# Deformable sampling: one tile of three with two sums, and one corner added by GpSimd

### What is the reference?

```python
out = relu(frozen_bn(conv2d(x, w1)))                 # 1024 -> 256 channels, 64x64 pixels
offset = conv2d(out, w_off, pad=1, bias=b_off)       # 18 = 9 taps x (y, x)
# deform_conv3x3: for each tap k and pixel, four corners of the shifted position
val = gather(y0, x0) * (wy0 * wx0) + gather(y0, x1) * (wy0 * wx1) \
    + gather(y1, x0) * (wy1 * wx0) + gather(y1, x1) * (wy1 * wx1)
out = einsum('nckhw,ock->nohw', val, w2)             # 9 taps x 256 channels -> 256
...
out = relu(frozen_bn(conv2d(relu(frozen_bn(out)), w3)) + x)
# second block: 1x1, 3x3 and 1x1 grouped convolutions with masks, residual, relu
```

### Which lines change?

In a group of three tiles only tile 2 keeps two sums (before: tiles 0 and 2). Tile 0 has one sum, with one scaling and three multiply-adds. Of tile 1 the corners 0, 1 and 2 go into its one sum as before; corner 3 is scaled by ScalarE into a spare part of `val`, and GpSimd adds that to the sum of tile 1, behind the gather that refills the buffer of tile 1. TensorE waits for this add ahead of a group's first transposes. Groups of two tiles stay as they were.

```diff
-two_sums = lambda t: t % 2 == 0
+two_sums = lambda g, t: t == (2 if GROUPS[g][2] == 3 else 0)
+POOL_ADDS = [g for g in range(len(GROUPS)) if GROUPS[g][2] == 3]
+POOL_ADD_AT = {g: n + 1 for n, g in enumerate(POOL_ADDS)}
+SPARE = 1
 sum_of = lambda t, corner: t + (t + 1) // 2 + corner // 2

 def first_corners(g, part):
     tiles = PARTS[g][part]
-    return [(t, 0) for t in reversed(tiles)] + [(t, 2) for t in tiles if two_sums(t)]
+    extra = [(1, 3)] if 1 in tiles and g in POOL_ADD_AT else []
+    return [(t, 0) for t in reversed(tiles)] + extra + [(t, 2) for t in tiles if two_sums(g, t)]

 def other_corners(g, part):
     tiles = PARTS[g][part]
-    work = [[(t, 1, 0), (t, 3, 2)] if two_sums(t) else [(t, 1, 0), (t, 2, 0), (t, 3, 0)] for t in reversed(tiles)]
-    return [w[i] for i in range(3) for w in work if i < len(w)]
+    work = [[(t, 1, 0), (t, 3, 2)] if two_sums(g, t) else [(t, 1, 0), (t, 2, 0), (t, 3, 0)] for t in reversed(tiles)]
+    return [w[i] for i in range(3) for w in work if i < len(w) and not (g in POOL_ADD_AT and w[i] == (1, 3, 0))]
...
+            def add_spare(g):
+                total = val[:, g % 2, sum_of(1, 0), :]
+                nc.gpsimd.tensor_tensor(total, total, val[:, g % 2, SPARE, :], ALU.add).then_inc(pool_added, 1)
...
                     if n >= GS:
+                        of, tile = tile_of(n - GS)
+                        if tile == 1 and of in POOL_ADD_AT:
+                            pool.wait_ge(first_corner, FIRST_AT[of, 1, 3])
                         pool.wait_ge(fma, TILE_USED[n - GS])
...
                     ).then_inc(gathered[n % GS], 16)
+                    if n >= GS and tile == 1 and of in POOL_ADD_AT:
+                        add_spare(of)
...
                     if m == 0:
                         pe.wait_ge(fma, FMA_DONE[g][part])
+                        if part == 0 and g in POOL_ADD_AT:
+                            pe.wait_ge(pool_added, POOL_ADD_AT[g])
                     for t in tiles:
-                        sums = [0, 2] if two_sums(t) else [0]
+                        sums = [0, 2] if two_sums(g, t) else [0]
...
-                    nc.scalar.activation(val[0:parts, g % 2, sum_of(t, corner), :],
+                    nc.scalar.activation(val[0:parts, g % 2, SPARE if corner == 3 else sum_of(t, corner), :],
```

More of the change, by code:

```diff
@@ L264, in build_program @@
         fma = sem("fma")
+        pool_added = sem("pool_added")
         val_turned = sem("val_turned")
@@ L444, in _, with tile_of @@
             pool.sem_inc(pool_waits, 1)
+            def tile_of(n):
+                g = max(g for g in range(len(GROUPS)) if TILE0[g] <= n)
+                return g, n - TILE0[g]
+            def add_spare(g):
+                total = val[:, g % 2, sum_of(1, 0), :]
+                nc.gpsimd.tensor_tensor(total, total, val[:, g % 2, SPARE, :], ALU.add).then_inc(pool_added, 1)
             n = 0
```

### What did one profiled run look like?

The page is one execution under the profiler, slowest core; times in us unless marked ns, Lnnn a source line. Parts: engine busy times, 40 slices in busy tenths (PEclk is TensorE's granted clock), DMA queues, the critical chain, the costliest instruction groups (busy, mean ns, idle before and its releaser), DMA issues.

```text
span 457.3 us, 7814 instructions; the slowest of 8 cores (446.0 to 457.3 us)
## 1 busy us (share of the span) xinstructions
PE 416.0 (91%) x2745; PEld 327.8 (72%) x2745; DVE 335.9 (73%) x769; ACT 263.9 (58%) x584; POOL 157.7 (34%) x165
## 2 busy tenths in 40 slices
PE   2799979999986778789999999999999999999994
PEld 1677758787534667679877987689767986797662
DVE  1765625553155789789988999798898999899464
ACT  1464425554214445587756776667677686667344
POOL 1100000000054446655565665454545474540000
PEclk9899979999997988989999999999999999999998
DMA  7999998994559887999999899999989999992206
GB/s 161 334 322 294 303 241 267 293 289 141 152 180 312 271 259 233 341 291 315 309 277 310 272 293 302 344 290 300 327 250 324 270 243 287 293 317 91 104 2 209
DMA packets 48982, 119.01 MB, mean 260 GB/s; under 512 B 5260, under 2 KB 19980, under 8 KB 48942
## 3 DMA queue, kind: packets, MB, share of 16 engines
q0 software_dynamic: 22400, 81.27, 57.8%
q1 hardware_dynamic: 25566, 35.65, 25.4%
q10 hardware_dynamic: 976, 1.57, 1.4%
HBM read 101.44 MB, written 17.05 MB: 259 GB/s over the span
## 4 chain that ended last, share of the span: by engine, by line
PE 54%; DVE 15%; SPq 10%; DMA 8%; issue 5%; ACT 4%; another core or an unknown queue 2%; POOL 1%; ACTq 1%; DVEq 0%; POOLq 0%
PE psV L582 8%; DVE val L1074 7%; PE psD L601 6%; PE psR L665 6%; DMA corners<-corner_table,samples 5%; PE psD L603 5%; PE psD L602 5%; DMA corner_table<-pixels 3%; SPq L359 3%; PE psA L624 3%; PE psA L629 3%; PE psA L625 3%; PE psR L648 2%; DVE valT_lo L1081 2%; SPq L373 2%
## 5 line engine op out<-in xcount | busy, mean ns | idle before, releaser
L458 POOL DMA_INDIRECT corners<-corner_table,samples x153 | 152.6, 998 | 185.8 <-DVE val L1074 93.4
L1074 DVE SCALAR_TENSOR_TENSOR val<-corners,samples,val 128x256 f32<-128x256 f32 (+1 forms) x360 | 150.7, 478 | 12.4 <-ACT val L821 6.6
L821 ACT ACTIVATE val<-corners,samples 128x256 f32<-128x256 f32 (+1 forms) x252 | 111.0, 499 | 48.7 <-DMA corners<-corner_table,samples 38.8
L601 PE MATMUL psD<-valT_hi,w_hi 128*128 128x384 f32 (+2 forms) x216 | 79.3, 367 | 12.6 <-DVE valT_lo L1081 10.6
L582 PE MATMUL psV<-const_sb,val 128*128 128x128 f32 x504 | 76.8, 281 | 6.3 <-DVE val L1074 3.7
L834 ACT ACTIVATE valT_hi<-psV 128x384 fp32r<-128x384 f32 (+2 forms) x108 | 49.3, 457 | 44.9 <-PE psV L582 37.3
L931 DVE TENSOR_TENSOR x_lo<-y,x_hi 128x512 fp32r<-128x512 f32 x64 | 41.4, 687 | 45.4 <-ACT x_hi L758 45.3
L582 PEld LDWEIGHTS psV<-const_sb,val 128*128 128x128 f32 x504 | 63.2, 145 | 11.0 <-issue 7.9
L603 PE MATMUL psD<-valT_lo,w_hi 128*128 128x384 f32 (+2 forms) x216 | 70.8, 328 | 0.0
L602 PE MATMUL psD<-valT_hi,w_lo 128*128 128x384 f32 (+2 forms) x216 | 70.5, 327 | 0.0
L1081 DVE TENSOR_TENSOR valT_lo<-psV,valT_hi 128x384 fp32r<-128x384 f32 (+2 forms) x108 | 53.8, 518 | 12.3 <-issue 6.4
(11 more groups left out here) (111 smaller groups left out, 516.7 us busy)
## 6 DMA issues: line engine op xcount, KB each, us to landing
y<-in_x SPq DMA_DIRECT2D x15, 1024.0 KB, 14.8
corner_table<-pixels SPq DMA_DIRECT2D x30, 256.0 KB, 5.7
out<-y SPq DMA_DIRECT2D x12, 384.0 KB
raw<-in_w POOLq DMA_DIRECT2D x6, 512.0 KB, 8.7
out<-y SPq DMA_DIRECT2D x8, 320.0 KB
corners<-corner_table,samples POOLq DMA_INDIRECT x153
out<-y SPq DMA_DIRECT2D x4, 256.0 KB
y<-in_x SPq DMA_DIRECT2D x3, 256.0 KB, 8.7
```

Of the source, the lines that this page charges most:

```text
L458: nc.gpsimd.indirect_dma_start(corners[0:parts, n % GS, :], None, cells, bass.IndirectOffsetOnAxis(ap=index.bitcast(U32), axis=0),).then_i ...
L601: pe.matmul(psD[o][:, 0:px], w2_hi[:, m, k, chunk], hi, start=k == 0 and m == 0, stop=False)
L821: nc.scalar.activation(val[0:parts, g % 2, sum_of(t, corner), :], corners[0:parts, n % GS, corner * CMID:(corner + 1) * CMID], ACT.Copy, s ...
L1074: v.scalar_tensor_tensor(total, corners[0:parts, slot, corner * CMID:(corner + 1) * CMID], sample(h, corner, t, k)[0:parts], total, ALU.mu ...
```

### How fast was the old version?

| | us |
|---|---|
| time, median of three runs | 487.05 |
| the three runs | 468.24, 487.05, 497.04 |
| the profiled execution's own time | 459.12 |
| its span, slowest core | 457.3 |
| TensorE busy | 416.0 (91%) |
| VectorE busy | 335.9 (73%) |
| ScalarE busy | 263.9 (58%) |
| GpSimd busy | 157.7 (34%) |

### What was expected?

No engine alone was taken to bound the sampling stretch. A wait of 0.7 to 0.9 us a group, less 0.44 slack and 0.28 transposes, left 0 to 9 us, taken as 4; on 487.05 it predicted 486 us, between 465 and 503.

### What happened to the run time?

The edit cost 7.4% of the run time.

The change made the kernel slower: 1.0744 times the time before, 95% interval 1.0668 to 1.082. The median of ten runs was 495.25 us (492.75 to 508.78) against 486.99 us (459.21 to 538.38). Eight of the ten runs of before, those behind its median among them, were in a slower state that any kernel here falls into at times; the ratio leaves such runs out, and where one die was in it in a trace, the rows are of a core of the other. Taken on the profiled execution of before (459.12 us), the ratio is 34 us.

What follows compares the result with a forecast made beforehand.

Steps and rivals of the forecast that it cites:

- 4 us more: Sampling stretch, whole kernel: the wait left after hiding, 0 to 9 us in all, taken as 4, about 1%.
- the slower case: Sampling groups: add slows VectorE's multiply-adds and third gather lands late, 18 us, time 500 us; slower by over 2%: chance 0.37.
- this chain: Before a group's first transposes: they wait for the add behind two gathers, ending 3.3 to 3.7 us behind the multiply-adds.
- The extra delay: TensorE before transposes: waits 1.4 to 1.8 us about every second group, 0.7 to 0.9 us a group on average.
- The step that failed: Sampling groups: after VectorE's slack and shorter transposes hide the wait, 0 to 0.2 us a group stays.
- VectorE's slack: Sampling stretch: VectorE's 4.73 idle us of 60 hide 0.44 us of the wait a group.
- the shorter transposes: TensorE in each group: two of ten transposes fewer hide 0.28 us of the wait.
- the strongest way to a slower kernel: Sampling groups: add slows VectorE's multiply-adds reading the same buffers, with a late third gather: 0.4 us a group, 18 us.
- The other half of that way: GpSimd's queue: each group's third gather, now behind the add, lands late; part of the 0.4 us a group.
- The gain of the fewer transposes: TensorE: two of ten transposes fewer save at most 0.28 us a group, 12.8 us over 45 groups; undiminished, 474 us.
- The estimate of the add: GpSimd's 128x256 add: between VectorE's multiply-add of that size, 0.41 us, and twice that.

### Why was the prediction wrong?

The prediction was no change (486 us on 487.05, 45% for within 2%), and the kernel became 7.4% slower. Its range, 465 to 503 us, held the median of 495.25 us by luck: it was drawn around 487.05 us, while by the ratio the time before that belongs to 495.25 us is 461 us (495.25 / 1.0744). As ratios the range is 0.955 to 1.033, and 1.0744 lies outside it. Its own sum does not give its time either: 4 us more on 487.05 are 491 us and not 486, and 18 more in the slower case 509 and not 500.

The main cause of the slowdown is the wait that the change puts in front of TensorE's transposes. GpSimd's add stands behind two gathers, and in every group from the 9th to the 45th the transposes come at least 3.8 us behind the last multiply-add of tiles 0 and 1, where before they came 1.5 to 4.0 us behind it. With the add replaced by a fill that lengthens no multiply-add, and the wait kept, the kernel took 1.0546 of the time before; with neither add nor wait 0.9946. With the add alone moved ahead of the gathers, and all else of the change kept, the time fell from 1.0744 to 1.0136.

- That the transposes would wait for this chain, and that it would end 3.3 to 3.7 us behind the multiply-adds, was foreseen, and it was sized too small. It ended at 3.80 us in the median of the 45 groups of the slowest core, since the first gather started 0.78 us behind the fifth multiply-add. The prediction read 0.39 us from the kernel before, but there tile 0 was finished by the fourth multiply-add and the gather had waited for that one; in the new order tile 0 is finished by the fifth. The extra delay, estimated at 0.7 to 0.9 us a group, was 1.58 us (mean delay from the fifth multiply-add to the first transposes, groups 9 to 45 of the slowest cores: 4.20 us after, 2.62 us before): the gather was 0.39 us later than read, and the transposes began another 0.36 us behind the add's end on average.
- **The step that failed** is what was to be left of this wait: 0 to 0.2 us a group, since VectorE's slack of 0.44 us a group and the shorter transposes (0.28 us) would hide nearly all of it. With the wait alone, behind a fill in the add's place, the period of a group rose from 5.44 to 5.89 us, so 0.45 us a group was left, or 20 us over 45 groups. With the add it rose to 6.18 us, by 0.74 us, which is 33 of the 34 us that were lost. The term of the sum that was mis-sized is the wait: 0.72 us taken from 1.58 would have left 0.86 us a group. And VectorE's slack did not go where the step put it: VectorE was idle for 0.53 us of a group before, and for 0.82 us with the wait alone. The slack was an average over a stretch, and the order of the work shows why it is not free where the wait falls. VectorE goes through its work in order, and the low parts of a group stand in that order between the multiply-adds of the next groups. Late transposes make the high part late, then VectorE waits for it (19.7 us from 190 to 370 us with the wait alone, 14.0 after the change, 2.9 before), and the multiply-adds behind it, and so the next add, are late too. What hid the rest of the longer delay is not shown.
- That the add might also slow VectorE's multiply-adds was named as the strongest way to a slower kernel, at 0.4 us a group or 18 us, and it was put at nothing in the sum. As VectorE's time that size was right: the multiply-adds that an add fell upon lasted 17.1 us longer in all (mean of the eight cores). With an add of the same size on a buffer of its own and no wait for it, the time was 1.0292, 3.5% over the kernel with neither, 16 us of 459; there the multiply-adds lasted 23.5 us longer, so the changed kernel's own part is less than that. The Trainium skill states such a conflict in "GPSIMD Engine Reference", Specifications: GpSimd shares its SBUF interfaces with VectorE, with contention where a VectorE instruction has two SBUF inputs. The trace agrees: multiply-adds overlapped by an add took 0.94 us in the median against 0.477 without (all cores of the profiled execution), while the low part, one of whose two inputs is in PSUM, took 0.558 (25 overlapped) against 0.551. The other half of that way, a third gather that lands late behind the add, did not come: ScalarE waited for gathers for 2.8 us from 190 to 400 us, where before it had waited for 26.9 us from 190 to 370.
- The two costs do not add up in full. Alone they come to 6.0% and 3.5%, together to 8.0% (1.0744 less 0.9946). Part of the longer multiply-adds goes into time in which VectorE would have waited: from the kernel with the wait alone to the changed one, VectorE's busy time rose by 0.48 us a group, its idle time fell by 0.19, and the period rose by 0.29.
- The gain of the fewer transposes, at most 12.8 us, was rightly not counted on as a faster kernel. Without add and wait they left 0.9946 (0.9886 to 1.0007), likely because VectorE (57.00 of 60 us) and the gathers (DMA share 0.96) set the pace as well.
- The estimate of the add, 0.41 to 0.82 us, held: 0.744 us in the median on the slowest core, and up to 1.02 us there against VectorE. By the Trainium skill ("GPSIMD Engine Reference", Elementwise — side-by-side cycle accounting) an add takes about 2.6 cycles per element, an estimate of 0.55 us for 256 elements at its 1.2 GHz, to which it adds a dispatch; the measured 0.744 us decides.

### What carries over to other kernels?

Work handed to an idle engine joins that engine's queue, and its result is as late as all that stands ahead of it: here two gathers and a semaphore made 3 us of delay for 0.74 us of work, and moving the add ahead of them gave back 6 of 7.4%. Before subtracting an engine's average slack from a new wait, follow the order of the work around the loop: here VectorE was idle for longer, not for less, once the wait was there. And price an add on GpSimd at both ends, as its own time and as VectorE's time in the instructions with two SBUF operands that it falls upon.

### What did the runs show of the hardware?

- An add on GpSimd does not slow VectorE's instruction with two SBUF operands a little: for most of the overlap it holds it. In the changed kernel adds and multiply-adds overlapped for 20.5 us a core, and the multiply-adds lasted 17.1 us longer by it; with the add ahead of the gathers it was 18.7 of 32.2 us. Overlapped multiply-adds doubled (0.477 to 0.94 us in the median) and reached 1.545 us on the slowest core, and the add itself went from 0.744 up to 1.02 us there.
- It is not the multiply-adds alone: a masked multiply of the second block with two SBUF operands took 1.00 us in the median under an add against 0.56 without, and the subtraction behind each block's result 1.42 against 0.55 (all cores of the changed kernel).
- A fill on GpSimd of about the same length, which reads nothing, left such multiply-adds as they were: 477 ns in the median, 553 ns at most. But it held up VectorE's copy of 128x256 in SBUF: 0.94 us in the median under a fill against 0.285 without (23 overlapped copies on the eight cores).
- From the end of the multiply-add that frees a buffer to the start of GpSimd's gather into it took 0.78 us in nearly every group of the slowest core (0.78 to 0.79 in 33 of the 37 groups from 9 to 45), a part of the chain that no busy time shows.
